# A 4-bit gated layer: down steps inside the gate loop, weight slices in the outer loop, down-weight halves two steps later

**Profiler page.** The page is one execution under the profiler, slowest core; times in us unless marked ns, Lnnn a source line. Parts: engine busy times, 40 slices in busy tenths (PEclk is TensorE's granted clock), DMA queues, the critical chain, the costliest instruction groups (busy, mean ns, idle before and its releaser), DMA issues.

```text
span 621.8 us, 11461 instructions
## 1 busy us (share of the span) xinstructions
PE 566.6 (91%) x4584; PEld 354.3 (57%) x4584; DVE 402.2 (65%) x863; ACT 334.7 (54%) x719; POOL 124.4 (20%) x158
## 2 busy tenths in 40 slices
PE   4879899887798998999899998999988999969997
PEld 4438655554445787755555554555655565468643
DVE  4667886656635477766666666677788875387325
ACT  3855666635424366655555665566777864425300
POOL 1520601554440000111111111111122221300000
PEclk9989899988899999999999999999999999989999
DMA  7996020200020266112020010202232302691000
GB/s 279 387 386 217 28 69 1 70 3 1 3 67 19 69 204 190 33 50 75 1 75 1 8 67 2 75 1 80 96 103 74 96 2 97 268 332 39 0 1 34
DMA packets 28211, 55.98 MB, mean 90 GB/s; under 512 B 2080, under 2 KB 5408, under 8 KB 28032
## 3 DMA queue, kind: packets, MB, share of 16 engines
q1 hardware_dynamic: 27584, 55.26, 25.8%
q10 hardware_dynamic: 576, 0.01, 0.0%
HBM read 53.95 MB, written 0.52 MB: 88 GB/s over the span
## 4 chain that ended last, share of the span: by engine, by line
PE 63%; DVE 20%; ACT 9%; DMA 4%; issue 2%; POOL 1%; SPq 1%; POOLq 0%; DVEq 0%
PE ps L1490 16%; PE ps L1492 15%; PE ps L1491 15%; PE ps L1767 3%; PE ps L1654 3%; DVE mem L1213 3%; DVE mem L1288 3%; DMA mem<-in_ctx 2%; ACT mem L878 2%; DVE mem L1317 2%; DVE mem L1383 2%; DVE mem L1026 2%; PE ps L1872 2%; DVE mem L1036 2%; ACT mem L901 1%
## 5 line engine op out<-in xcount | busy, mean ns | idle before, releaser
L1490 PE MATMUL ps<-mem 128*128 128x512 f16 (+4 forms) x880 | 274.4, 318 | 18.5 <-DVE mem L1320 9.1
L1491 PE MATMUL ps<-mem 128*128 128x512 f16 (+4 forms) x880 | 277.0, 317 | 0.0
L1492 PE MATMUL ps<-mem 128*128 128x512 f16 (+4 forms) x880 | 269.9, 317 | 0.0
L1490 PEld LDWEIGHTS ps<-mem 128*128 128x128 f16 (+1 forms) x880 | 86.3, 98 | 88.8 <-DVE mem L1320 22.6
L1492 PEld LDWEIGHTS ps<-mem 128*128 128x128 f16 (+1 forms) x880 | 86.5, 98 | 55.8 <-issue 0.8
L1491 PEld LDWEIGHTS ps<-mem 128*128 128x128 f16 (+1 forms) x880 | 85.9, 98 | 49.6 <-issue 1.3
L616 POOL TENSOR_SCALAR mem<-mem 128x544 f32<-128x544 f32 x64 | 48.7, 761 | 277.0 <-DVE mem L1296 277.0
L878 ACT ACTIVATE mem<-ps,mem 128x544 f32<-128x544 f32 x64 | 45.7, 714 | 56.3 <-DVE mem L1291 56.1
L658 ACT ACTIVATE mem<-ps 128x512 f16<-128x512 f32 x64 | 38.1, 595 | 57.5 <-PE ps L1492 56.9
L1036 DVE SCALAR_TENSOR_TENSOR mem<-ps,mem 128x512 f16<-128x512 f32 x64 | 43.9, 686 | 38.1 <-ACT mem L658 38.1
L1317 DVE TENSOR_TENSOR mem<-ps,mem 128x512 f16<-128x512 f32 x64 | 44.2, 691 | 16.0 <-ACT mem L901 15.9
(11 more groups left out here) (175 smaller groups left out, 641.8 us busy)
## 6 DMA issues: line engine op xcount, KB each, us to landing
mem<-in_wo SPq DMA_DIRECT2D x9, 1024.0 KB, 5.4
mem<-in_ctxT SPq DMA_DIRECT2D x8, 1024.0 KB, 6.3
mem<-in_wq SPq DMA_DIRECT2D x8, 1024.0 KB, 5.3
mem<-in_ctx SPq DMA_DIRECT2D x7, 1024.0 KB, 14.9
mem<-in_ffn_gate SPq DMA_DIRECT2D x1, 2496.0 KB, 8.8
mem<-in_ffn_up SPq DMA_DIRECT2D x1, 2496.0 KB, 14.4
mem<-in_ffn_down SPq DMA_DIRECT2D x1, 2304.0 KB, 9.2
mem<-in_wq SPq DMA_DIRECT2D x1, 2048.0 KB, 16.2
```

The lines of the kernel that those rows point to most:

```text
L1490: pe.matmul(dst, l_hi, r_hi, start=first, stop=False)
L1491: pe.matmul(dst, l_hi, r_lo, start=False, stop=False)
L1492: return pe.matmul(dst, l_lo, r_hi, start=False, stop=last)
```

**Starting point.**

| what | value |
|---|---|
| time, median of 3 runs | 623.08 us (622.74 to 623.58) |
| the profiled execution's own time | 623.62 us |
| its span in the profile | 621.8 us |
| TensorE (PE) busy | 566.6 us, 91% |
| VectorE (DVE) busy | 402.2 us, 65% |
| ScalarE (ACT) busy | 334.7 us, 54% |
| GpSimd (POOL) busy | 124.4 us, 20% |
| chain that ended last | PE 63%, DVE 20%, ACT 9%, DMA 4% |
| gate step matmuls (L1654) | 26.8 us busy, 12.5 us idle before, ended by DVE L1213 |
| DVE group sums (L1213) | 27.8 us busy, 16.9 us idle before |

**Task.**

```python
Wg = dequant_gptq(gate_qweight, gate_scales, gate_zeros, GROUPSIZE)   # [512, 1376]
Wu = dequant_gptq(up_qweight, up_scales, up_zeros, GROUPSIZE)         # [512, 1376]
Wd = dequant_gptq(down_qweight, down_scales, down_zeros, GROUPSIZE)   # [1376, 512]
gate = x2 @ Wg
up = x2 @ Wu
inter = gate * jax.nn.sigmoid(gate) * up
out = (inter @ Wd).astype(jnp.float16)
...
x = x + _L0_ffn_ref(_layernorm(x, axis=-1), ...)
x = x + _L1_xattn_ref(_layernorm(x, axis=-1), ctx_4096, ...)
```

**Patch.** Three things. The gate tiles are taken slice by slice: the block number runs fastest and the slices follow in `ORDER`, so that the tiles of a down-weight slice are consecutive. From step 6 on, each step of the loop ends with the down step of the tile six before it; the last six follow the loop. A down step serves both token tiles, so both PSUM banks are under way together, and both end with the last step. And `down_hi` and `down_lo` of slices 0 to 2 run in steps 5, 8 and 11 instead of 3, 6 and 9.

```diff
+DOWN_LAG = 6
...
+        def tile_of(n):
+
+            return n % NB, ORDER[n // NB]
+
+        def scale_of(i, n, g):
+
+            b, j = tile_of(n)
+            return sT[0:BW[b], i, b * NJ + j, g:g + 1]
+
         def gu_tile(n):
 
-            b, j = divmod(n, NJ)
+            b, j = tile_of(n)
             return BW[b], slice(j * NW + b * P, j * NW + b * P + BW[b])
...
-                if n in (3, 6, 9):
+                if n in (5, 8, 11):
                     down_hi(n // 3 - 1)
...
-                if n in (3, 6, 9):
+                if n in (5, 8, 11):
                     down_lo(n // 3 - 1)
...
+            def down0(n):
+                b, j = tile_of(n)
+                pe.wait_ge(in0_ready, n + 1)
+                pe.wait_ge(wd_ready, n // NB + 1)
+                block = slice(b * D, (b + 1) * D)
+                for t in range(NT):
+                    cols = slice(t * P, (t + 1) * P)
+                    r = three(ps[:, t, :], in0_hi[0:BW[b], n, cols], in0_lo[0:BW[b], n, cols],
+                              wd_hi[0:BW[b], j, block], wd_lo[0:BW[b], j, block], n == 0, n == FT0 - 1)
+                    if n == FT0 - 1:
+                        r.then_inc(dn0_ready, 1)
+
...
                 gate_up0(n).then_inc(gu0_ready, 1)
                 early(9 + n)
+                if n >= DOWN_LAG:
+                    down0(n - DOWN_LAG)
             early(21)
-            for t in range(NT):
-                for i, n in enumerate(b * NJ + j for j in range(NJ) for b in range(NB)):
-                    if t == 0:
-                        pe.wait_ge(in0_ready, n + 1)
-                        pe.wait_ge(wd_ready, ORDER.index(n % NJ) + 1)
-                    m = gu_tile(n)[0]
-                    cols, block = slice(t * P, (t + 1) * P), slice((n // NJ) * D, (n // NJ + 1) * D)
-                    r = three(ps[:, t, :], in0_hi[0:m, n, cols], in0_lo[0:m, n, cols], wd_hi[0:m, n % NJ, block],
-                              wd_lo[0:m, n % NJ, block], i == 0, i == FT0 - 1)
-                r.then_inc(dn0_ready, 1)
+            for n in range(FT0 - DOWN_LAG, FT0):
+                down0(n)
```

More of the change, by code:

```diff
@@ L807, in _ @@
                     act.wait_ge(prod0_ready, n - 1)
-                act.activation(acc_g[0:m, u], ps[0:m, banks[0], 0:TOK], ACT.Identity, scale=sT[0:m, 0, n, 0:1])\
+                act.activation(acc_g[0:m, u], ps[0:m, banks[0], 0:TOK], ACT.Identity, scale=scale_of(0, n, 0))\
                    .then_inc(acc_begun, 1)
-                act.activation(acc_u[0:m, u], ps[0:m, banks[0], TOK:2 * TOK], ACT.Identity, scale=sT[0:m, 1, n, 0:1])\
+                act.activation(acc_u[0:m, u], ps[0:m, banks[0], TOK:2 * TOK], ACT.Identity, scale=scale_of(1, n, 0))\
                    .then_inc(acc_begun, 1)
-                act.activation(acc_x[0:m, u], ps[0:m, banks[3], TOK:2 * TOK], ACT.Identity, scale=sT[0:m, 1, n, 3:4])\
+                act.activation(acc_x[0:m, u], ps[0:m, banks[3], TOK:2 * TOK], ACT.Identity, scale=scale_of(1, n, 3))\
                    .then_inc(act_read, 1)
@@ L1213, in group_sum @@
                 return dve.scalar_tensor_tensor(acc[0:m, u], ps[0:m, GU_BANKS[g], i * TOK:(i + 1) * TOK],
-                                                sT[0:m, i, n, g:g + 1], acc[0:m, u], ALU.mult, ALU.add)
+                                                scale_of(i, n, g), acc[0:m, u], ALU.mult, ALU.add)
             def down_lo(order):
```

**After the run.** New time over old: 0.9823, so faster.

The changed kernel takes 612.87 us (median of 4 runs, 611.68 to 614.74) against 623.1 us; the ratio is 0.9823, 95% interval 0.9804 to 0.9843, so the gain is 1.8% and clear of no change. The profiled execution has a span of 611.1 us, 10.7 us less than before.

The account below looks back on a forecast made before the run. The 4-bit layer's loop was taken as bounded by TensorE and the hand-over back to it; 7.5 + 4.2 + 2 - 0.6 - 0.8 - 0.5 = about 11.8 us gain, taken as 11, gave 612 us, range 608.5 to 617.

Parts of the forecast that it names:

- held back 0.8 us in case the clock fell elsewhere: Whole kernel: the terms sum to about 11.8 us; 11 us was taken, since the clock may fall elsewhere.
- The slow gate steps: 4-bit layer's loop: gate steps behind three long waits run slowly after idle time, costing 3 x 1.4 = 4.2 us.
- the three pile-ups: 4-bit layer's loop: long waits from the down-weight halves cost about 7.5 us of extra waiting, plus 4.2 us of slow gate steps.
- the short waits: Loop steps 6 to 11: down steps cover the readers' time, removing the 0.4 us waits of five steps, 2 us.
- A wait at gate step 6: Loop, step 6: a loss of about 0.6 us, where VectorE still has the first half to do.
- Wait for the fourth down-weight slice: After the last gate step: slice lands at 11.1 us, TensorE needs it at 10.4 us; loss about 0.8 us.
- The two token tiles end together: Layer's end: tiles end 0.65 us apart, so the first's normalisation no longer hides under the second's matmuls; loss 0.5 us.
- The slower way, 627 us: Halves at steps 8 and 11 beside query splits bring idle time back, tail adds 3 us and slow-clock down steps; slower 0.03.

**Why the prediction was right.**

The forecast was 612 us with a range of 608.5 to 617; measured were 612.87 us. The direction, the cause and the large terms held; the fourth slice's wait was clearly mis-sized, one small wait did not come, and the two parts of the change turned out to overlap. The forecast had put 13.7 us on the side of the gains (9.5 us of waits, 4.2 us of slow matmuls) and 1.9 us on the side of new waits. Measured were 13.9 us (9.4 and 4.5 us) and 2.7 us. It had then held back 0.8 us in case the clock fell elsewhere; between the first gate step and the end of the layer it did not.

**Main cause.** In the kernel before, TensorE stood idle ahead of gate steps 5, 8 and 11 for 3.25, 2.79 and 3.37 us, and then ran those steps slowly (2.74, 3.28 and 3.35 us instead of 1.95). Each of these pile-ups began with ScalarE standing about 2.3 us for GpSimd to scale the last third of a down-weight slice (what the forecast calls GpSimd's product); the halves then took 1.5 us of ScalarE and 1.8 us of VectorE before the gate step's banks were read. The change takes away both: the waits ahead of the gate steps fall from 12.5 to 3.1 us, and every gate step takes 1.93 to 1.95 us. From the first gate step to the first matmul behind the layer the kernel takes 98.7 us before and 87.4 us after, 11.2 us less. TensorE's waits in it fall by 6.7 us (12.5 + 1.7 before; 3.1 + 2.2 + 1.7 + 0.5 after); the other 4.5 us are matmuls that ran at the lower clock before, 3.6 us of them in the gate steps and the rest in the matmuls right behind them.

**The slow gate steps were put down to the idle time ahead of them, at 4.2 us.** That is shown: with 13 needless matmuls in each of the three waits, and nothing else changed, the gate steps took 1.93 to 1.95 us and the kernel 619.25 us against 623.47 us; the same stretch was 3.8 us shorter, net of 0.7 us of small waits that came new. The granted clock in the slow steps was 0.56 to 0.68 of 2.4 GHz, so for most of their time the lower level, 1.2 GHz, and it was 1.00 throughout the loop after the change. The Trainium skill says in "TensorE: Matmul & The Clock Gate", What's actually happening, that the throttled state is the default and that activity releases it. The trace agrees: the granted clock was low behind idle time, and with that time filled the same gate steps ran at full speed.

**Two changes were each credited with their own part of the idle time.** Moving the down-weight halves was to end the three pile-ups (7.5 us of waits and 4.2 us of slow gate steps), and the down steps were to cover the short waits (2 us). The two mend largely the same thing. With the halves moved and the down projection left where it was the kernel took 615.8 us; with the down steps in the loop and the halves back in steps 3, 6 and 9 it took 616.7 us. Each alone gives 7.7 and 6.8 us of about 10 (stretch: 8.2 and 7.5 us of 11.2), and together they give far less than their sum. In the second case ScalarE stood 2.33 us for GpSimd just as before, but the 1.3 us of down matmuls in a step left only 0.70 and 1.31 us of the waits at steps 8 and 11, and behind these the gate steps ran at full speed; only the first pile-up, ahead of the first down step, stayed nearly whole (2.79 us of 3.25). Before that run the halves in their old place had been expected to cost 8 us; they cost 3.8 us. The new order of the gate tiles, which the down steps need, was in that run too and was not run by itself.

**A wait at gate step 6, because VectorE still had the first down-weight half to make, 0.6 us.** It did not come: step 6 waited 0.42 us and step 7 not at all. The one longer wait, 0.71 us at step 5, follows a split of VectorE that took 2.47 us instead of 0.70, beside GpSimd. That split is as long with the halves back in steps 3, 6 and 9 (2.48 us), and 0.70 us with the halves moved and the old order of the tiles; so it comes with the rest of the change and not with the moved halves.

**Wait for the fourth down-weight slice, 0.8 us.** This term was mis-sized: it was 2.2 us. The slice was ready 12.5 us after the last gate step, not 11.1 as reckoned. GpSimd's addition took 2.21 us there instead of its usual 0.72, for the third slice's half, now in step 11, ran on VectorE at the same time; nothing in the forecast stood for that. With the third half one step earlier the slice was ready 11.2 us after the last gate step and the wait was 0.8 us, the value of the forecast.

**The two token tiles end together, so the first one's normalisation is no longer hidden, 0.5 us.** This held nearly: a new wait of 0.5 us ahead of the first tile's transposes, and in all 8.9 us from the start of the last down matmul (177.60 us) to the next projection instead of 8.1 us (from 189.16 us), so 0.8 us.

**The slower way, 627 us** (idle time back at steps 8 and 11, where halves and query splits meet) did not occur, because TensorE's own 5.85 us in a step now outlast its readers. Without the down steps in the loop it did occur, in part: behind the second half TensorE waited 2.22 us.

The measured gain, 10.2 us in the medians, is 1 us below the 11.2 us of the stretch. Half of that is the later start of the first gate step in the profiled execution (99.08 against 98.59 us); in two of the experiments (the halves back in their old steps, and the third half in step 10) it began at 100.3 us, though nothing ahead of it differs. The granted clock does: there it was 0.81 between 40 and 50 us and 0.93 between 80 and 90 us, against 0.89 and 1.00 in the changed kernel. So differences of about 1 us between medians are not taken for an effect here.

**What to carry to other kernels.**

When one engine hands over to others and waits for them, look at what stands ahead of its longest waits, not at the mean wait: here three late side jobs made 9.4 of 12.5 us, and about another 4 us by the clock. Independent matmuls between two hand-overs and a later place for the side job cure the same wait, so price them together, not one by one. A side job moved to the last step of a loop delays what follows the loop: leave it a step before the end.

**What the runs showed of the hardware.**

In these runs VectorE and GpSimd slowed one another where both read from SBUF. `down_lo`, a VectorE instruction with two inputs in SBUF, takes 1.76 us where GpSimd stands idle or starts behind it; beside GpSimd's instructions it took 2.52 and 3.21 us, and the addition of GpSimd 2.21 us instead of 0.72. The group sums, VectorE's instructions with one input in PSUM, took 480 ns on average before and after, whatever GpSimd did. Lists of lines, loop and end of the layer, first of the kernel before and then of the kernel after (L603 and L613 are GpSimd's addition, L1219 and L1229 `down_lo`, and L1026 before and L1036 after VectorE's splits of context and query weights):

```profile
L1213 DVE SCALAR_TENSOR_TENSOR mem<-ps,mem 128x256 f32<-128x256 f32 (+1 forms) x60 | 27.8, 480 | 16.9 <-ACT mem L808 15.6
L603 POOL TENSOR_TENSOR mem<-mem 128x256 f32<-128x256 f32 (+1 forms) x12 | 9.4, 787 | 11.1 <-DVE mem L1213 11.1
L1026 DVE SCALAR_TENSOR_TENSOR mem<-mem 128x512 f16<-128x512 f32 x9 | 7.2, 805 | 0.3 <-ACT mem L650 0.3
L1219 DVE SCALAR_TENSOR_TENSOR mem<-mem 128x1536 f16<-128x1536 f32 x4 | 7.0, 1758 | 13.2 <-ACT mem L800 13.2
```

```profile
L1036 DVE SCALAR_TENSOR_TENSOR mem<-mem 128x512 f16<-128x512 f32 x9 | 11.9, 1320 | 0.3 <-ACT mem L660 0.3
L613 POOL TENSOR_TENSOR mem<-mem 128x256 f32<-128x256 f32 (+1 forms) x12 | 14.1, 1174 | 9.9 <-DVE mem L1223 9.9
L1229 DVE SCALAR_TENSOR_TENSOR mem<-mem 128x1536 f16<-128x1536 f32 x4 | 9.3, 2328 | 4.1 <-ACT mem L810 4.1
```

In the splits, the additions and `down_lo` together 11.7 us of busy time came on top, though the work is the same. The 7.0 us of the additions and of `down_lo` come from the moved halves: with the halves back in steps 3, 6 and 9 these two take 9.4 and 7.0 us again. In those steps a half waited for GpSimd to scale the last third of the down-weight slice, and it was made while GpSimd stood waiting for ScalarE. Moved two steps later the halves no longer wait and run into GpSimd's next instructions. The 4.7 us of the splits are only in part theirs, as the split of 2.47 us shows. The Trainium skill, "SBUF — State Buffer", Who interferes with whom, says that a VectorE instruction with two SBUF inputs contends with a GpSimd instruction that reads SBUF, and that what they share is an exclusive lock. The times agree: the third slice's half began at 164.51 us, beside GpSimd's scaling, which ended at 165.41 us; the half ended at 167.03 us, and GpSimd's addition, begun at 165.41 us, only 0.6 us after that.

In the loop the clock fell behind waits of TensorE of 2.79 to 3.37 us and stayed at 1.00 behind waits of 2.21 and 2.22 us. That is no bound, for the length of the last wait alone does not settle it. Earlier in the kernel before, a single wait of 1.90 us, with short matmuls of attention ahead of it, was followed by a stretch at 0.50 (74.75 to 77.8 us):

```profile
74.75 3.01 PE L1633 MATMUL ps<-mem 32*32 32x64 f32 x128 [1.90 <-DVE mem L1161]
```

And near the end of the program one and the same wait, 2.80 us and 2.79 us long, left the clock at 0.50 for the next 1.2 us in the kernel before, and at 1.00 for the next 0.7 us in the kernel with the third half in step 10.
